# Row-maximum pass with both heads of a pair in one item

## What was changed

An item now holds both heads of a pair, so that there are half as many items. Each head's product contracts over 64 rows (q against k without the low parts of q), head A in rows 0 to 63 of the array and head B in rows 64 to 127, into two neighbouring PSUM banks of one tile. There is one such tile, where there were two banks in turn. Off the diagonal one reduction takes the 1024 columns of both heads; on the diagonal one masked maximum a head takes all columns, with a mask of 512 columns that is zero but for the last 128, and writes its unused result back into the bank. The items no longer wait for the second copy of k and the low parts of q.

```diff
@@ -60,8 +60,8 @@
 TILES = SEQ // P
 PER_BLOCK = BLOCK // P
 UNITS = sum(PER_BLOCK * (b + 1) for b in range(BLOCKS))
-ITEMS = 2 * UNITS
-AHEAD = 44
+ITEMS = UNITS
+AHEAD = 22
 RING = 5
...
@@ -77,7 +77,7 @@
 
 
 UNIT = [(b, j) for b in range(BLOCKS) for j in range(PER_BLOCK * (b + 1))]
-ITEM = [(b, h, r, ch) for b in range(BLOCKS) for h in (A, B) for r in range(PER_BLOCK) for ch in range(b + 1)]
+ITEM = [(b, r, ch) for b in range(BLOCKS) for r in range(PER_BLOCK) for ch in range(b + 1)]
...
-    ("end", "q", 0), ("items", 0, 8), ("shift", 0), ("v", 1), ("turn", 2), ("k", 1), ("end", "k", 1),
-    ("turn", 3), ("q", 1), ("end", "q", 1), ("unit", 0), ("k", 2), ("items", 8, 14), ("q", 2),
-    ("items", 14, 16), ("end", "k", 2), ("unit", 1), ("end", "q", 2), ("items", 16, 20), ("unit", 2), ("v", 2),
-    ("items", 20, 26), ("unit", 3), ("shift", 1), ("v", 3), ("items", 26, 32), ("k", 3), ("end", "k", 3),
-    ("q", 3), ("unit", 4), ("end", "q", 3), ("items", 32, 34), ("v", 4), ("items", 34, 40), ("v", 5),
-    ("items", 40, 44), ("unit", 5), ("v", 6), ("items", 44, 48), ("v", 7), ("items", 48, 52), ("sum", 0),
-    ("items", 52, 56), ("end", "sum", 0), ("unit", 6), ("items", 56, 57), ("unit", 7), ("items", 57, 59),
-    ("shift", 2), ("items", 59, 60),
+    ("end", "q", 0), ("items", 0, 4), ("shift", 0), ("v", 1), ("turn", 2), ("k", 1), ("end", "k", 1),
+    ("turn", 3), ("q", 1), ("end", "q", 1), ("unit", 0), ("k", 2), ("items", 4, 7), ("q", 2),
+    ("items", 7, 8), ("end", "k", 2), ("unit", 1), ("end", "q", 2), ("items", 8, 10), ("unit", 2), ("v", 2),
+    ("items", 10, 13), ("unit", 3), ("shift", 1), ("v", 3), ("items", 13, 16), ("k", 3), ("end", "k", 3),
+    ("q", 3), ("unit", 4), ("end", "q", 3), ("items", 16, 17), ("v", 4), ("items", 17, 20), ("v", 5),
+    ("items", 20, 22), ("unit", 5), ("v", 6), ("items", 22, 24), ("v", 7), ("items", 24, 26), ("sum", 0),
+    ("items", 26, 28), ("end", "sum", 0), ("unit", 6), ("items", 28, 29), ("unit", 7), ("items", 29, 30),
+    ("shift", 2),
...
 def items_at(pair, s):
 
     now, u = at_step(pair, s)
-    found = []
-    for k in (2 * u + AHEAD, 2 * u + AHEAD + 1):
-        of, k = (now + 1, k - ITEMS) if k >= ITEMS else (now, k)
-        if of.exists:
-            found.append((of, k))
-    return found
+    of, k = (now + 1, u + AHEAD - ITEMS) if u + AHEAD >= ITEMS else (now, u + AHEAD)
+    return [(of, k)] if of.exists else []
...
-        part_max = sb("part_max", [P, BLOCKS, 2 * PER_BLOCK, BLOCKS + 1])
+        part_max = sb("part_max", [P, BLOCKS, 2 * PER_BLOCK, BLOCKS])
...
-        junk = [sb(f"junk_{i}", [P, P]) for i in range(2)]
...
-        mask_qk = sb("mask_qk", [P, P])
+        mask_qk = sb("mask_qk", [P, BLOCK])
...
-        max_ps = [ps(f"max_{i}", [P, BLOCK]) for i in range(2)]
+        max_ps = ps("max_ps", [P, 2, BLOCK])
...
         def item_bank(pair, k):
 
             if pair.i is None and pair.off == 0 and k in EARLY_ITEMS:
-                return (max_ps[0], max_ps[1], st_ps[0][:, 0, :], st_ps[0][:, 1, :])[k % 4], 4
-            return max_ps[k % 2], 2
+                return (max_ps, st_ps[0])[k % 2], 2
+            return max_ps, 1
...
             def item(pair, k):
 
-                b, h, r, ch = ITEM[k]
-                if h == A and r == 0 and ch == 0:
-                    wait(pe, drained["q"], pair.count(BLOCKS, b + 1))
-                    wait(pe, k_twice[b], pair.count(32, 32))
+                b, r, ch = ITEM[k]
+                if r == 0 and ch == 0:
+                    wait(pe, hi_done["q"], pair.count(2 * BLOCKS, 2 * b + 2))
+                    wait(pe, hi_done["k"], pair.count(2 * BLOCKS, 2 * b + 2))
                 to, ago = item_bank(pair, k)
                 wait(pe, max_taken, pair.count(ITEMS, k + 1 - ago))
                 w = BLOCK if ch < b else max(SMALLEST_N, P * (r + 1))
-                pe.matmul(to[:, 0:w], qx[pair.parity][h][:, BLOCK * b + P * r:BLOCK * b + P * (r + 1)],
-                          kx[pair.parity][h][:, BLOCK * ch:BLOCK * ch + w], start=True, stop=True
-                          ).then_inc(max_made, 1)
+                for h, rows in ((A, slice(0, HEAD)), (B, slice(HEAD, P))):
+                    mm = pe.matmul(to[:, h, 0:w], qx[pair.parity][h][rows, BLOCK * b + P * r:BLOCK * b + P * (r + 1)],
+                                   kx[pair.parity][h][rows, BLOCK * ch:BLOCK * ch + w], start=True, stop=True)
+                mm.then_inc(max_made, 1)
...
             def item(pair, k):
 
-                b, h, r, ch = ITEM[k]
-                row = PER_BLOCK * h + r
+                b, r, ch = ITEM[k]
                 wait(dve, max_made, pair.count(ITEMS, k + 1))
                 logits, ago = item_bank(pair, k)
                 if ch < b:
-                    dve.tensor_reduce(part_max[:, b, row, ch:ch + 1], logits[:, :], AX.X, ALU.max
-                                      ).then_inc(max_taken, 1)
+                    dve.tensor_reduce(part_max[:, b, r:2 * PER_BLOCK:PER_BLOCK, ch:ch + 1], logits[:, :, :], AX.X,
+                                      ALU.max).then_inc(max_taken, 1)
                 else:
-                    wait(dve, max_taken, pair.count(ITEMS, k - 1))
-                    if r:
-                        dve.tensor_reduce(part_max[:, b, row, b:b + 1], logits[:, 0:P * r], AX.X, ALU.max)
-                    else:
-                        dve.memset(carrier[:, :], 0.0)
-                    dve.tensor_tensor_reduce(out=junk[row % 2][:, :], in0=logits[:, P * r:P * (r + 1)],
-                                             in1=mask_qk[:, :], scale=1.0, scalar=LOWEST, op0=ALU.add, op1=ALU.max,
-                                             accum_out=part_max[:, b, row, b + 1:b + 2]).then_inc(max_taken, 1)
+                    w = P * (r + 1)
+                    dve.memset(columns[:, 8 + k % 2:9 + k % 2], 0.0)
+                    for h in (A, B):
+                        row = PER_BLOCK * h + r
+                        ins = dve.tensor_tensor_reduce(
+                            out=logits[:, h, 0:w], in0=logits[:, h, 0:w], in1=mask_qk[:, BLOCK - w:BLOCK], scale=1.0,
+                            scalar=LOWEST, op0=ALU.add, op1=ALU.max, accum_out=part_max[:, b, row, b:b + 1])
+                    ins.then_inc(max_taken, 1)
                 if k + 1 == ITEM_END[b]:
                     wait(dve, max_taken, pair.count(ITEMS, k + 1))
 
                     wait(dve, filled["shift"], pair.count(BLOCKS, b - 1))
-                    dve.tensor_reduce(row_max[b % 2][:, :], part_max[:, b, :, 0:b + 2], AX.X, ALU.max
+                    dve.tensor_reduce(row_max[b % 2][:, :], part_max[:, b, :, 0:b + 1], AX.X, ALU.max
                                       ).then_inc(row_max_done, 1)
...
-            pool.affine_select(out=mask_qk[:, :], in_=mask_qk[:, :], compare_op=ALU.is_ge, fill=MASKED, base=0,
-                               pattern=[[-1, P]], channel_multiplier=1).then_inc(consts, 1)
+            pool.affine_select(out=mask_qk[:, BLOCK - P:BLOCK], in_=mask_qk[:, BLOCK - P:BLOCK],
+                               compare_op=ALU.is_ge, fill=MASKED, base=0, pattern=[[-1, P]], channel_multiplier=1).then_inc(consts, 1)
```

More of the change, by code:

```diff
@@ L239, in build @@
         fix = sb("fix", [P, TILES])
-        columns = sb("columns", [P, 8])
+        columns = sb("columns", [P, 10])
         eps, bo_sb, scale_sb, scale_used, per_scale, carrier, pool_carrier, warm = (
@@ L659, in _ @@
                     pe.wait_ge(max_taken, max([e[2] for e in BEFORE[:n] if e[0] == "items"]))
-                    pe.transpose(max_ps[0][:, 0:P], tw_f[:, :], ident[:, :]).then_inc(twt_turned, 1)
+                    pe.transpose(max_ps[:, 0, 0:P], tw_f[:, :], ident[:, :]).then_inc(twt_turned, 1)
                     pe.wait_ge(twt_done, 1)
@@ L756, in _ @@
                     act.wait_ge(twt_turned, 1)
-                    act.copy(twT[:, :], max_ps[0][:, 0:P]).then_inc(twt_done, 1)
+                    act.copy(twT[:, :], max_ps[:, 0, 0:P]).then_inc(twt_done, 1)
             def step(pair, s):
```

## The program it belongs to

```python
q = (x @ Wq).reshape(N, S, HEADS, HEAD_DIM).transpose(0, 2, 1, 3)
k = (x @ Wk).reshape(N, S, HEADS, HEAD_DIM).transpose(0, 2, 1, 3)
v = (x @ Wv).reshape(N, S, HEADS, HEAD_DIM).transpose(0, 2, 1, 3)
logits = jnp.einsum('nhid,nhjd->nhij', q, k) * scale
causal = 1000000000.0 * (jnp.tril(jnp.ones((S, S), dtype=logits.dtype)) - 1.0)
logits = logits + causal[None, None, :, :]
attn = jax.nn.softmax(logits, axis=-1)
out = jnp.einsum('nhij,nhjd->nhid', attn, v)
```

## Where the time went without the edit

| | before |
|---|---|
| median of 3 executions | 997.83 us (989.9 to 997.96) |
| span of the profiled execution, first to last instruction | 987.6 us |
| TensorE busy (PE) | 910.9 us, 92% |
| TensorE weight load (PEld, overlaps PE) | 485.0 us, 49% |
| VectorE busy (DVE) | 811.1 us, 82% |
| ScalarE busy (ACT) | 427.5 us, 43% |
| GpSimd busy (POOL) | 507.8 us, 51% |
| chain that ended last, by engine | PE 66%, DVE 17%, issue 9%, POOL 3%, ACT 3% |
| largest lines of that chain | L621 20%, L600 12%, L584 10%, L603 9%, L829 3% |
| mean granted TensorE clock | 0.979 of full speed |

### Its profile

How to read it: one execution, slowest core, us unless ns; L and a number is a source line. 1 busy time by engine, 2 the same in 40 slices (tenths; PEclk the granted TensorE clock), 3 DMA queues, 4 the chain that set the end, 5 groups by cost and what they waited for, 6 DMA issues and landing times.

```text
span 987.6 us, 15735 instructions
## 1 busy us (share of the span) xinstructions
PE 910.9 (92%) x3929; PEld 485.0 (49%) x3929; DVE 811.1 (82%) x1849; ACT 427.5 (43%) x605; POOL 507.8 (51%) x588
## 2 busy tenths in 40 slices
PE   4778999989999999989999999989999899998983
PEld 2544554445554554545554454545555455554442
DVE  7558889779887889789887788888887898869885
ACT  2432444344543454345543444345543444333541
POOL 6534455654356454654456454663446554663560
PEclk9999999999999999999999999999999999998995
DMA  3100120111000120111001111111101111100000
GB/s 88 33 22 15 44 65 1 23 30 34 11 12 14 35 58 29 23 30 32 12 1 24 36 44 43 22 30 23 22 1 22 25 44 44 22 11 1 22 1 21
DMA packets 27928, 26.48 MB, mean 27 GB/s; under 512 B 11200, under 2 KB 19136, under 8 KB 27328
## 3 DMA queue, kind: packets, MB, share of 16 engines
q1 hardware_dynamic: 27840, 25.46, 10.4%
HBM read 3.28 MB, written 1.05 MB: 4 GB/s over the span
## 4 chain that ended last, share of the span: by engine, by line
PE 66%; DVE 17%; issue 9%; POOL 3%; ACT 3%; DVEq 0%; DMA 0%; POOLq 0%; ACTq 0%
PE o_ps L621 20%; PE st L600 12%; PE max L584 10%; PE st L603 9%; DVE part_max L829 3%; PE misc L557 3%; PE misc L536 3%; POOL acc L1107 2%; DVE o_norm L820 2%; PE misc L504 2%; DVE acc L862 2%; PE misc L517 1%; DVE w_split L872 1%; PE misc L506 1%; PE misc L505 1%
## 5 line engine op out<-in xcount | busy, mean ns | idle before, releaser
L1107 POOL TENSOR_TENSOR acc<-acc,probs 128x512 f32<-128x512 f32 (+5 forms) x256 | 339.8, 1327 | 252.9 <-ACT probs L719 235.9
L719 ACT ACTIVATE probs<-st 128x1024 f32<-128x1024 f32 (+1 forms) x320 | 286.7, 897 | 362.5 <-PE st L603 288.8
L829 DVE TENSOR_REDUCE part_max<-max 128x1 f32<-128x512 f32 x384 | 255.0, 685 | 80.7 <-PE max L584 74.0
L621 PE MATMUL o_ps<-probs,v 128*64 128x512 f32 (+3 forms) x1280 | 306.1, 557 | 5.5 <-POOL probs L1082 4.5
L862 DVE TENSOR_TENSOR acc<-acc,probs 128x512 f32<-128x512 f32 (+1 forms) x192 | 178.0, 927 | 1.6
L621 PEld LDWEIGHTS o_ps<-probs,v 128*64 128x64 f32 x1280 | 63.5, 135 | 102.2 <-issue 82.4
L1103 POOL TENSOR_TENSOR acc<-probs 128x512 f32<-128x512 f32 (+2 forms) x32 | 54.2, 1693 | 94.3 <-ACT probs L719 94.3
L834 DVE TENSOR_REDUCE part_max<-max 128x1 f32<-128x256 f32 (+1 forms) x188 | 76.6, 407 | 13.5 <-PE max L584 13.5
L1081 POOL TENSOR_TENSOR columns<-columns 128x1 f32<-128x1 f32 x128 | 33.0, 258 | 89.5 <-ACT probs L719 87.1
L600 PE MATMUL st<-qx_0a,kx_0a 128*128 128x512 f32 (+2 forms) x160 | 75.9, 475 | 3.3 <-issue 3.3
L600 PE MATMUL st<-qx_1a,kx_1a 128*128 128x512 f32 (+2 forms) x160 | 73.6, 460 | 0.0
(11 more groups left out here) (161 smaller groups left out, 1414.2 us busy)
## 6 DMA issues: line engine op xcount, KB each, us to landing
v<-xn SPq DMA_DIRECT2D x4, 1024.0 KB, 4.5
kx_0a<-kx_0a SPq DMA_DIRECT2D x16, 128.0 KB, 2.2
kx_0b<-kx_0b SPq DMA_DIRECT2D x16, 128.0 KB, 2.3
kx_1a<-kx_1a SPq DMA_DIRECT2D x16, 128.0 KB, 2.3
kx_1b<-kx_1b SPq DMA_DIRECT2D x16, 128.0 KB, 2.3
x_sb<-in_L_attn_x SPq DMA_DIRECT2D x4, 256.0 KB, 3.4
qy_0a<-qx_0a SPq DMA_DIRECT2D x8, 128.0 KB, 2.2
qy_0b<-qx_0b SPq DMA_DIRECT2D x8, 128.0 KB, 2.3
```

Source lines behind the costliest of these rows:

```text
L621: mm = pe.matmul(o_ps[HEAD * h:HEAD * (h + 1), c0:BLOCK], v_sb[pair.parity][:, j, HEAD * h:HEAD * (h + 1)], probs[u % RING][:, h, c0:BLOCK ...
L719: act.activation(probs[u % RING][:, :, c0:BLOCK], st_ps[u % 2][:, :, c0:BLOCK], ACT.Exp, scale=SCALE).then_inc(probs_done, 1)
L829: dve.tensor_reduce(part_max[:, b, row, ch:ch + 1], logits[:, :], AX.X, ALU.max).then_inc(max_taken, 1)
L1107: pool.tensor_tensor(to[:, :, c0:BLOCK], to[:, :, c0:BLOCK], probs[u % RING][:, heads, c0:BLOCK], ALU.add).then_inc(acc_pool, 1)
```

## Timing with the edit

New time over old: 1.0173, so slower.

The changed kernel took 1010.46 us (median of 4 executions, 1009.39 to 1013.89) against 996.48 us before (median of 4, 989.9 to 997.96): a ratio of 1.0173, 95% interval [1.0128, 1.0218]. It is slower, where about 34 us less had been forecast. The profiled span grew from 987.6 to 1009.5 us. That is 21.9 us where the medians lie 14.0 us apart, because the profiled execution of the kernel before was its fastest (989.9 us) and that of the changed kernel an ordinary one (1011.2 us): what follows from the two traces is somewhat larger than the difference between typical executions.

A forecast was written before the change was run, and what follows sets the result against it. The prediction took TensorE to bound the loop: 62 us saved there, less 20 us taken back by other engines, less 8 us before the loop, about 34 us gained. It forecast 962 us, range 928 to 1003.

The forecast's parts named there:

- TensorE bounds the loop: Steady loop, from 120 to 440 us: TensorE is the limit, busy 308.61 of 320 us, against 271.04 for VectorE.
- The row halves overlap: Row-maximum products: the two heads' products run at once in the array's row halves, as value products do in column halves.
- A pair saves 0.2 us of TensorE: Loop step: the two row-maximum products hold TensorE about 0.35 us instead of 0.56, 0.2 us less.
- 62 us had been booked: TensorE in the loop: the saving of 0.2 us a pair over about 312 steps, 62 us less.
- The 20 us set aside for other engines: Loop: VectorE's sums, GpSimd's additions and the exponentials take back perhaps a third of the gain, 20 us.
- VectorE gets 56 us shorter, off the path: VectorE: merged reductions save 28 us, diagonal maxima 28 us; off TensorE's path, but leaving VectorE room for a faster TensorE.
- The loop covers the wait for the whole maximum: Loop: value products and next scores, about 1.9 us, cover the next pair's wait for the 1.22 us maximum.
- Some 8 us lost before the loop: Before the loop, items stand back to back, so waiting for the whole maximum costs some 8 us.
- The rival: Loop: halves run in turn, TensorE saves nothing, late VectorE stalls it 0.1 us a step, about 1029 us; slower: 0.14.

## Review

### Why the prediction was wrong

- **TensorE bounds the loop: right.** In the six pairs of the steady loop (2 to 7 of 8) it was busy for 653.69 of 676.4 us before and 654.17 of 684.5 after.
- **The row halves overlap: right.** The products of the two heads start 3 ns apart (median in the loop). The forecast took it from the value products, whose single times add up to more than twice their busy time; that alone says little, since the records of pipelined products overlap anyway (158 row-maximum products of 395 ns before were 62.4 us against 51.3 busy). The Trainium skill's page "TensorE: Matmul & The Clock Gate", section "Part 3: Packing small matmuls — row/col tiling", tells of concurrent tiles that start some 4 ns apart; the trace agrees.
- **A pair saves 0.2 us of TensorE: this step failed.** From the last score product to the value products a step of 512 columns took 791 ns before and 756 ns after: 35 ns saved, not 200. The forecast looked only at the time from the first head to the values, which fell from 557 to 430 ns (350 had been estimated), and left out the way into the pair. Overlap removed 228 ns between the two products. The way in grew by 92 ns (234 to 326) and the way out, from the second head to the values, by 101 ns (326 to 427). In the trace the 64-row weights are loaded only when their products begin, no longer under the last score product; that this load is what takes the time is likely, but not shown. That the 64-row shape brings it is shown: with the changed kernel's products over 128 rows the distances were 233, 232 and 326 ns again. With 256 columns, on the diagonal, the sum even rose from 443 to 524 ns. With 28 of a pair's 40 steps at 512 columns and 8 at 256, that is 0.98 us less 0.65 us a pair: nothing that shows in 1000 us, where 62 us had been booked. Summed over the 240 steps of the six pairs, waits included, this way took 184.7 us before and 189.1 after. The 20 us set aside for other engines taking back part of the gain had nothing to act on.
- **Weights are loaded early only for like shapes here.** In the Trainium skill's page "TensorE: Matmul & The Clock Gate", a sentence of the same section says that weight loads overlap running products only when their row groups differ, while another also lets a load into the background weight buffer go ahead. The trace does not agree with the first: a 128-row load started together with a 128-row score product in the kernel before (both at 503.11 us), and it is the 64-row load that started only with its own product; the measurement decides. The 64-column loads of the value products, too, began only with their products in both kernels.
- **VectorE gets 56 us shorter, off the path: partly right.** Its busy time fell by 34 us (811.1 to 776.9). The reduction over both heads took 1224 ns, as forecast; the masked maximum over up to 512 columns took 512 ns on average and 141 ns more to read its result, against 82 before. None of it shortened the kernel.
- **The loop covers the wait for the whole maximum: this failed too.** TensorE's idle time ahead of the row-maximum products rose from 25.6 to 43.6 us over the span. In the six pairs of the steady loop it rose from 9.9 to 18.4 us, and these pairs took 684.5 instead of 676.4 us. Most steps did cover the wait; in 14 of the 240 TensorE waited over 0.3 us, in four of them 2.2 to 2.3 us, behind a VectorE instruction of 2.9 us. With nothing changed in the kernel before but that wait, for both items of the preceding couple, the kernel took 1006.23 us, ratio 1.0132 [1.0073, 1.0191].
- **Some 8 us lost before the loop: the term was too small.** Between the two traces it was 13.3 us. The wait was foreseen; that TensorE's clock would follow was not. From 40 to 100 us the granted clock was 0.93 of full speed before and 0.61 after, so the products, the projections and the scores between the waits ran for long at 1.2 GHz. With needless products put into those waits the clock there was 0.95, the second pair's scores began at 183.8 instead of 190.6 us, and the kernel took 1004.45 us instead of 1010.46.
- **The rival was right in the outcome, wrong in its mechanism.** It had TensorE stall for VectorE, and it did; but the halves do not run one after the other, and 1029 us overstates the loss.

The main cause: the overlap bought 35 ns a step of 512 columns instead of 200 and cost time in the narrow ones, so that TensorE's busy time in the six pairs stayed as it was (653.69 and 654.17 us) and nothing paid for the longer waits. One tile of two banks behind one VectorE instruction added 18.0 us of idle time to TensorE, and before the loop its granted clock fell from 0.93 to 0.61 of full speed, which cost 6.0 of the 14.0 us between the medians, by the run that held the clock up with added products. Idle time and slow clock lie partly over each other and are not to be added.

What stays open: neither half of the change is innocent alone, and the two do not add up. The scores of pair 2, at 177.3 us before, began at 190.3 us with the wait alone, at 191.0 with the 64-row products alone, and at 190.6 with both; the granted clock from 40 to 100 us was 0.77, 0.60 and 0.61. Why the 64-row products lower it without longer recorded waits is not shown. On 128 rows with the merged VectorE instruction the kernel took 1015.62 us, and with 64-row products but a bank and an instruction for each head 1012.58 us, although its recorded idle time ahead of the products was no longer than before (23.9 us). In that second form about 10 of 13.7 us before the loop were the clock: with added products the scores of pair 2 began at 180.6 instead of 191.0 us. Its six pairs stayed 9 to 11 us longer than before (685.3 and 687.5 us), and only part of that is seen, in second products that wait for their bank. The clock may be another part: over the six pairs the granted clock was 0.997 of full speed before, 0.988 in the changed kernel and 0.985 with 64-row products in banks of their own (averages of the traces' clock records, from the scores of pair 2 to those of pair 8). By estimate from these shares that is at most about 6 us of the 8.1 us that the changed kernel lost there and about 8 of the 11.1 of the other; no run held the clock up inside the loop. Products of 64 rows with two tiles of two banks in turn were not tried.

### What to carry to other kernels

Before booking an overlap of packed products, price the way into the packed shape and the way out of it: read the distances between starts on both sides, not the products' own; here a lone pair between full-array products gained 35 of 231 ns. Merging two consumers' instructions over two banks turns double buffering into single buffering, however short the merged instruction is: here that wait alone took the kernel from 996.88 to 1006.23 us. And where TensorE waits often, look at the granted clock of that stretch: part of the loss may be the clock, and a run with filler products tells how much.

### What the runs showed of the hardware that was not expected

With 64-row products between full ones, the way in was 92 ns longer and the way out 101 ns longer than with 128-row products (512 columns), and about the same with 256 columns (89 and 103 ns). The way from 128-row products with 128 columns of weights to the value products, with 64, was already 326 ns where like followed like in 231.

With 64-row products that had banks of their own, TensorE was busy for 49.73 of 60 us between 40 and 100 us, by its records no less than before (48.09 us), yet the granted clock was 0.60 there against 0.93; part of that busy time is the slower clock itself. What the clock follows, these runs do not settle.

Fifty-two needless products made the changed kernel 6.0 us faster (1010.46 to 1004.45 us), with the granted clock from 40 to 100 us at 0.95 instead of 0.61.
